# Inputs laid out in advance, and halves of turned tiles added by VectorE

## What was changed

All inputs arrive in the layout in which the products read them, several small ones joined in one array; the transposes of the gate matrix, of the weights and of x, and their copies, are left out. The tiles of two halves are turned as they are, and VectorE adds the halves. The routing weights of a part (6 or 3 tiles) are turned by one transpose, and lie in memory by tiles, so that the load for an expert's rows takes three pieces of 128 elements. In the last batch every second multiplication by the routing weights is VectorE's instead of GpSimd's. The list of turns is another one.

```diff
-            sp.dma_start(xin, x[0:1, :, :, :].rearrange("a o (t p) f -> p (a o t) f", p=P)).then_inc(x_in, 16)
+            for h in range(2):
+                sp.dma_start(x_rows[C * h:C * h + C, :], x[b:b + 1, :, :].rearrange("a c t -> (a c) t")).then_inc(x_in, 16)
...
-                    m = pe.transpose(PS[:, k, tile(i)], gate_rows[t % 4][:, tile(4 * h + i)], ident[:, :])
...
-            act.dma_start(gate_rows[t % 4], gamma[t * P:(t + 1) * P, :]).then_inc(p_g[t % 4], 16)
+            act.dma_start(gT[:, t, :], gamma[t * P:(t + 1) * P, :]).then_inc(p_g[t], 16)
...
-                    m = pe.transpose(PS[:, k, tile(t)], hi_lo_of(hi_lo, 4 * c + t), ident[:, :])
...
-                m = pe.matmul(PS[:, k, C * t:C * t + C], yT[:, tile(t)], fold[:, :], start=True, stop=True)
+                    m = pe.transpose(PS[:, k, tile(t)], yT[:, tile(4 * c + t)], ident[:, :])
...
-            dve.tensor_tensor(xin, PS[:, k, :].rearrange("p (t c) -> p t c", t=NTI), every(bo_row[:, :], NTI), ALU.add)\
+                dve.tensor_copy(xin[:, 4 * c:4 * c + 4, :], o[:, :, 0, :]).then_inc(y_half, 1)
+                dve.wait_ge(y_half, upto(y_half, c + 1))
+                dve.tensor_tensor(xin[:, 4 * c:4 * c + 4, :], xin[:, 4 * c:4 * c + 4, :], o[:, :, 1, :], ALU.add)\
...
-                    m = pe.matmul(PS[:, k, 66 * t:66 * t + C + 1], oT[:, tile(3 * c + t)], fold_a[:, :],
+                    m = pe.transpose(PS[:, k, tile(t)], oT[:, tile(3 * c + t)], ident[:, :])
...
+                step(dve.tensor_copy(att_s[:, :, 1:C + 1], o[:, :, 0, :]))
+                done()
+                dve.tensor_tensor(att_s[:, :, 1:C + 1], att_s[:, :, 1:C + 1], o[:, :, 1, :], ALU.add).then_inc(av_rows, 1)
                 dve.wait_ge(av_rows, upto(av_rows, c + 1))
+                dve.tensor_reduce(att_s[:, :, 0], att_s[:, :, 1:C], AX.X, ALU.add, negate=True)
+                step(dve.reciprocal(rden[:, cs, :], att_s[:, :, C:C + 1]))
...
-                m = pe.matmul(PS[:, k, C * t:C * t + C], oT_y[:, tile(3 * c + t)], fold[:, :], start=True, stop=True)
+                m = pe.transpose(PS[:, k, tile(t)], oT_y[:, tile(3 * c + t)], ident[:, :])
...
+                pe.transpose(PS[0:NE * part.m, k, 0:P], flat3(wt[:, part.ts, :]), ident[:, :]).then_inc(w_turned, 1)
-                    for t in range(3):
-                        m = pe.transpose(PS[0:NE, k, tile(t)], wt[:, 3 * c + t, :], ident[:, :])
...
-                    sp.dma_start(hid[p0:p1, u % HIDS, 0:WIDTH[c]],
-                                 w_rows[b, e:e + 1, c * CW:c * CW + WIDTH[c]].broadcast_to([p1 - p0, WIDTH[c]]))\
+                    sp.dma_start(hid[p0:p1, u % HIDS, :].rearrange("p (t q) -> p t q", t=3),
+                                 w_rows[b, 3 * c:3 * c + 3, e:e + 1, :].rearrange("t e q -> e t q").broadcast_to([p1 - p0, 3, P]))\
...
+                    if b == B - 1 and u % 2 == 0 and u:
...
+                        dve.tensor_tensor(hid[0:gv, v % HIDS, 0:wide], ring_y[0:gv, v % 4, 0:wide],
+                                          hid[0:gv, v % HIDS, 0:wide], ALU.mult).then_inc(e_hid_v, 1)
...
-        BEHIND = {"x": 0, "u": 20, "y": 76, "v": 75, "w": 61}
+        BEHIND = {"x": 0, "u": 53, "y": 77, "v": 92, "w": 75}
```

More of the change, by code:

```diff
@@ L69, in every @@
             return ap.unsqueeze(1).broadcast_to([ap.shape[0], n, ap.shape[1]])
-        ident = sb("ident", [P, P])
+        table_s = sb("table_s", [P, 608])
+        ident = table_s[:, 0:P]
         identr = sb("identr", [P, P], FR)
         above = sb("above", [P, P], FR)
-        cos = sb("cos", [P, NT, HD])
-        sin = sb("sin", [P, NT, HD])
-        tri = sb("tri", [P, NE * NE])
+        cos, sin = (table_s[:, P + NT * HD * i:P + NT * HD * (i + 1)].rearrange("p (t d) -> p t d", t=NT) for i in range(2))
+        tri, ln1_b, ln2_b = (table_s[:, 416 + 64 * i:480 + 64 * i] for i in range(3))
         gT = sb("gT", [P, NTI, T_IMG])
[L81 to L85, removed]
+        tok_s = sb("tok_s", [P, 4])
+        bq_c, bk_c, a_c, bo_c = (tok_s[:, i:i + 1] for i in range(4))
         nhalf = sb("nhalf", [P, 1])
         bv_row = sb("bv_row", [P, C])
-        ln1_b = sb("ln1_b", [P, C])
-        ln2_b = sb("ln2_b", [P, C])
         tq_s = sb("tq_s", [P, 2, P], FR)
@@ L133, in early_fusion_kernel @@
         att = first.take(P, 3, C)
+        att_s = first.take(P, 3, C + 1)
         second = Region(region, 2112)
@@ L189, in early_fusion_kernel @@
         PS = ctx.enter_context(nc.psum_tensor("PS", [P, 8, HALF], F32))
[L192 to L195, removed]
+        x_in = sem("x_in", 48)
+        x_hi = sem("x_hi", 2)
+        x_lo = sem("x_lo", 2)
         kq_sum = sem("kq_sum", 4)
@@ L205, in early_fusion_kernel @@
         y_cols = sem("y_cols", 2)
-        y_turned = sem("y_turned", 1)
-        y_biased = sem("y_biased", 1)
+        y_turned = sem("y_turned", 2)
+        y_half = sem("y_half", 2)
+        y_added = sem("y_added", 2)
         h_rows = sem("h_rows", 1)
@@ L411, in early_fusion_kernel @@
         p_w2_in = sem("p_w2_in")
-        p_g = [sem("p_g%d" % i) for i in range(4)]
+        p_g = [sem("p_g%d" % i) for i in range(NTI)]
         p_set = sem("p_set")
@@ L430, in early_fusion_kernel @@
-        gate_rows = [gates_flat[:, 0:T_IMG], gates_flat[:, T_IMG:2 * T_IMG],
-                     pair_y[:, :, :, :].rearrange("p a t c -> p (a t c)")[:, 0:T_IMG], region[:, 2112:2112 + T_IMG]]
-        stage = hi_lo_u[:, :, :, :].rearrange("p t a c -> p t (a c)")
+        p_ch_s = sem("p_ch_s")
+        COUNT = {"set": 0, "chain": 0, "setup": 0}
+        flat = xv[0:C, :, :].rearrange("p t c -> p (t c)")
+        tok_f, attn_k, tok_o = flat[:, 0:384], flat[:, 384:448], flat[:, 448:512]
+        stage = hi_lo_u[:, :, :, :].rearrange("p t a c -> p (t a c)")[:, 0:P].rearrange("p (a c) -> p a c", a=2)
@@ L433, in early_fusion_kernel @@
         ring_flat = ring_y[:, :, :].rearrange("p a b -> p (a b)")
[L434 to L437, removed]
+        wstage = [ring_flat[:, NG * P * i:NG * P * (i + 1)] for i in range(2)]
         flat_Y = Y[:, :, :].rearrange("p t c -> p (t c)")
-        above_f, qkv_f = flat_Y[:, 0:P], flat_Y[:, P:P + 256]
+        above_f, wo_f, rw_f, qkv_f = (flat_Y[:, a:b] for a, b in ((0, P), (P, P + C), (192, 200), (200, 456)))
@@ L458, in first_loads @@
[L458 to L463, removed]
+            sp.dma_start(stage, tok_w.rearrange("p (a c) -> p a c", a=2)).then_inc(p_tok, 16)
+            sp.dma_start(flat[:, 0:512], tok_a).then_inc(p_tok, 16)
+            load_x(sp, 0)
@@ L464, in first_loads @@
+            sp.dma_start(tok_s[:, :], tok_c).then_inc(p_tok_c, 16)
+            sp.dma_start(table_s[:, :], table).then_inc(p_id, 16)
             sp.wait_ge(p_set, 2)
             sp.dma_start(H[0:LAST, NTI, :], txt[0:1, :, :].rearrange("a t f -> (a t) f")).then_inc(x_in, 16)
[L467 to L482, removed]
@@ L519, in first_products @@
         def first_products(pe, banks):
[L520 to L538, removed]
+            k = Lender(banks, "first", 0).next()
+            pe.wait_ge(p_tok, 32)
+            banks.fill(k, p_dv, 1)
+            pe.matmul(PS[:, k, 0:C], tok_f[:, 0:P], tok_o, start=True, stop=True)
@@ new lines, in first_products, with link, parts @@
+            pe.matmul(PS[:, k, C:P], tok_f[:, P:2 * P], attn_k, start=True, stop=True)
+            pe.matmul(PS[:, k, P:P + C], tok_f[:, 256:384], tok_o, start=True, stop=True).then_inc(p_pe, 1)
+        def link(dve, ins, chain="chain"):
+            own = p_ch if chain == "chain" else p_ch_s
+            COUNT[chain] += 1
+            ins.then_inc(own, 1)
+            dve.wait_ge(own, COUNT[chain])
+        def parts(dve, w, cs, src, chain="chain"):
+            link(dve, dve.tensor_copy(w[:, 0, cs], src), chain)
@@ L558, in first_weights @@
-            dve.wait_ge(p_set, 4)
-            dve.wait_ge(p_pe, 2)
-            parts(dve, vo_s, slice(0, C), PS[:, 1, 0:C])
-            for h in range(2):
-                parts(dve, a_s, slice(C * h, C * h + C), PS[:, 1, C:P])
-            dve.tensor_copy(bv_row[:, :], PS[:, 1, P:P + C]).then_inc(p_dv, 1)
-        S_NAMES = ["gates"] * (2 * NTI) + ["consts", "heads"] + ["rows"] * 6 + ["down"] * 2 + ["ready"]
-        SETUP_BEFORE = {0: 4, 12: 4, 13: 1, 14: 1, 15: 1, 16: 1, 17: 1, 18: 1, 19: 1, 20: 1, 22: 1, 23: 1, 24: 1, 25: 1, 26: 1, 27: 1, 28: 1, 29: 1, 30: 1, 33: 1, 60: 1}
@@ L570, in groups_of @@
-        def groups_of(j):
-            return range(4 * (j % 3), min(4 * (j % 3) + 4, NG))
+            k = Lent("first", 0).next()
+            dve.wait_ge(p_tok, 32)
+            for w, i in ((tk_s, 1), (tq_s, 0)):
+                for h in range(2):
+                    parts(dve, w, slice(C * h, C * h + C), stage[:, i, :])
+            dve.wait_ge(p_set, 4)
+            dve.wait_ge(p_pe, 1)
+            parts(dve, vo_s, slice(0, C), PS[:, k, 0:C])
+            for h in range(2):
+                parts(dve, a_s, slice(C * h, C * h + C), PS[:, k, C:P])
@@ L624, in setup_scalar, with setup_tensor @@
```

(165 more changed lines are left out.)

203 lines of the change are left out of this document (57 added, 146 removed), and 16 rows, old and new, of the table TURNS_OF_A_BATCH.

## The program it belongs to

```python
q, k, v = x @ Wq + bq, x @ Wk + bk, x @ Wv + bv
y = einsum('bts,bsd->btd', d_gamma * einsum('btd,bsd->bts', q, k), v) @ Wo + bo
h = where(y >= 0, y, prelu_a * y)
h = concatenate([h, txt], axis=1)                    # (8, 1101, 64)
h = h + attn(layernorm(h))                           # softmax(q k^T / 8) x, Wq and Wk only
u = layernorm(h)
a = u + causal_rope_attention(rmsnorm(u, ln1_w)) @ wo.T
flat = rmsnorm(a, ln2_w)
weights = top 2 of softmax(flat @ router_w.T), normalized   # 8 experts
out = h + a + sum_e weights[e] * (silu(flat @ w1[e].T) * (flat @ w3[e].T)) @ w2[e].T
```

## Where the time went without the edit

| What | Value |
|---|---|
| time, median of 3 runs | 1391.33 us (1387.99 to 1393.51) |
| profiled execution, its own time | 1390.31 us |
| its span | 1388.6 us |
| mean granted TensorE clock | 0.981 |
| TensorE matmul busy | 1264.9 us, 91% |
| TensorE weight load busy | 924.0 us, 67% |
| VectorE busy | 951.5 us, 69% |
| ScalarE busy | 726.4 us, 52% |
| GpSimd busy | 606.5 us, 44% |
| DMA moved | 60.81 MB in 65384 packets |
| chain that ended last | PE 63%, DVE 13%, issue 7%, ACT 6%, POOL 5%, DMA 4% |

### Profiler output for the unedited kernel

One profiled execution on the slowest core, in us unless ns is written; L12 is line 12 of the kernel. 1 busy time (PEld: TensorE's weight loads), 2 busy tenths in 40 slices (PEclk: granted clock), 3 DMA queues, 4 the chain that ended last, 5 costly groups with the idle time before them and its releaser, 6 DMA issues.

```text
span 1388.6 us, 22776 instructions
## 1 busy us (share of the span) xinstructions
PE 1264.9 (91%) x8011; PEld 924.0 (67%) x8011; DVE 951.5 (69%) x2107; ACT 726.4 (52%) x1456; POOL 606.5 (44%) x624
## 2 busy tenths in 40 slices
PE   4686989899998999999999999999999999998876
PEld 3464657676776767676776767677676767666554
DVE  2444766796759867697658967597668967598253
ACT  3333356554665456554656456564656446552642
POOL 1601441466217651457216662367315652262244
PEclk9988999999999999999999999999999999999998
DMA  5100000320013100230012200230002200130032
GB/s 163 36 0 9 1 1 1 82 89 14 10 36 96 54 9 1 76 92 18 9 36 85 64 9 1 59 99 27 9 20 91 75 9 1 47 105 26 9 100 83
DMA packets 65384, 60.81 MB, mean 44 GB/s; under 512 B 30456, under 2 KB 64184, under 8 KB 65272
## 3 DMA queue, kind: packets, MB, share of 16 engines
q1 hardware_dynamic: 64120, 55.17, 13.9%
q10 hardware_dynamic: 1152, 4.19, 0.9%
HBM read 56.79 MB, written 2.55 MB: 43 GB/s over the span
## 4 chain that ended last, share of the span: by engine, by line
PE 63%; DVE 13%; issue 7%; ACT 6%; POOL 5%; DMA 4%; SPq 2%; POOLq 0%; DVEq 0%; ACTq 0%
PE PS L698 13%; PE PS L699 11%; PE PS L1326 6%; PE PS L1382 6%; PE PS L1364 5%; PE PS L837 4%; PE PS L759 4%; PE PS L1469 4%; PE PS L693 4%; DMA ring_y<-w_rows 3%; DVE ring_y L1820 2%; DVE nmp_y L1618 2%; ACT ring_y L1519 2%; POOL ring_y L1931 2%; DVE region L1169 2%
## 5 line engine op out<-in xcount | busy, mean ns | idle before, releaser
L1931 POOL TENSOR_TENSOR ring_y<-ring_y 128x384 f32<-128x384 f32 (+3 forms) x264 | 271.8, 1045 | 202.6 <-DVE ring_y L1820 139.6
L1519 ACT ACTIVATE ring_y<-PS 128x668 f32<-128x668 f32 (+5 forms) x288 | 182.2, 669 | 88.5 <-PE PS L1364 87.8
L1584 ACT ACTIVATE ring_y<-PS 128x384 f32<-128x384 f32 (+3 forms) x264 | 124.2, 476 | 147.0 <-PE PS L699 140.1
L1279 POOL TENSOR_TENSOR ring<-ring,gT 128x512 f32<-128x512 f32 x128 | 162.8, 1291 | 84.9 <-ACT ring L912 84.2
L1618 DVE TENSOR_REDUCE nmp_y<-PS 128x2 f32<-128x736 f32 (+4 forms) x176 | 168.9, 990 | 40.6 <-PE PS L1331 21.7
L698 PE MATMUL PS<-fT,w_s 128*128 128x384 f32 (+2 forms) x528 | 184.9, 352 | 1.2 <-DVE ring_y L1820 0.8
L699 PE MATMUL PS<-fT,w_s 128*128 128x384 f32 (+2 forms) x528 | 173.7, 331 | 0.0
L1820 DVE TENSOR_TENSOR ring_y<-PS,ring_y 128x384 f32<-128x384 f32 (+3 forms) x264 | 136.8, 530 | 38.8 <-ACT ring_y L1584 35.2
L1326 PE MATMUL PS<-kT,qT 128*128 128x368 f32 (+5 forms) x480 | 144.0, 380 | 10.3 <-DVE ring_y L1820 5.5
L1364 PE MATMUL PS<-qT,kT 128*128 128x334 f32 (+2 forms) x576 | 138.0, 333 | 5.3 <-ACT ring_y L1519 3.3
L698 PE MATMUL PS<-qa,ka 128*128 128x384 f32 (+2 forms) x344 | 133.9, 391 | 1.2 <-ACT qb L941 0.6
(11 more groups left out here) (239 smaller groups left out, 2593.8 us busy)
## 6 DMA issues: line engine op xcount, KB each, us to landing
ring_y<-w_rows SPq DMA_DIRECT2D x48, 192.0 KB
ring_y<-w_rows SPq DMA_DIRECT2D x24, 167.0 KB
ring_y<-w_rows SPq DMA_DIRECT2D x16, 189.0 KB
ring_y<-w_rows SPq DMA_DIRECT2D x16, 186.0 KB
ring_y<-w_rows SPq DMA_DIRECT2D x16, 135.0 KB
ring_y<-w_rows SPq DMA_DIRECT2D x16, 132.0 KB
ring_y<-w_rows SPq DMA_DIRECT2D x16, 129.0 KB
qp<-in_L_tok_d_gamma_batched ACTq DMA_DIRECT2D x4, 512.0 KB, 4.4
```

Source lines behind the costliest of these rows:

```text
L1279: pool.tensor_tensor(ring[:, n % 6, :], ring[:, n % 6, :], gT[:, n % NTI, half(n // NTI)], ALU.mult)\
L1519: act.activation(heads_of(u // 2)[0:key, :, p, keep:WIDTH[c]], PS[0:key, k:k + 2, keep:WIDTH[c]], ACT.Exp, scale=HD ** -0.5).then_inc(bx_e ...
L1584: act.activation(ring_y[0:GW[g], u % 4, 0:wide], PS[0:GW[g], k, 0:wide], ACT.Silu).then_inc(e_silu, 1)
L1931: pool.tensor_tensor(hid[0:gw, u % HIDS, 0:wide], ring_y[0:gw, u % 4, 0:wide], hid[0:gw, u % HIDS, 0:wide], ALU.mult)\
```

## A guess before measuring

It took TensorE to bound the kernel for most of its time. From 1391 us it took off 34 in the batches and 25 at the start and added 12 at the end: 1344 us, range 1308 to 1382.

## Measured

Run time went up by 3.6%.

The changed kernel takes 1439.66 us (median of 4 runs, 1437.14 to 1442.15); the kernel before, run beside it, takes 1389.66 us. The ratio is 1.0356, with a 95% interval of 1.0325 to 1.0388: slower by 3.6%, about 50 us.

What follows compares the result with a forecast made beforehand.

Steps and rivals of the forecast that it cites:

- 12 us more: At the end: 12 us added for expert steps waiting on routing-weight loads in 512 B pieces and for the stages' longer stagger.
- the batches were to give back 34 us: In the batches: 44 us saved on TensorE, of which 10 us counted as lost to waits, entered as 34 us less.
- TensorE's saving, 44 us: On TensorE over the batches: cheaper folds 23 us, transposes of x gone 11.6, fewer routing-weight transposes 9.5; together 44 us.
- The 10 us allowed for such waits: In the batches: 10 of the 44 us counted as lost to short VectorE chains behind the turned tiles.
- The start, 25 us forecast: At the start: inputs already turned bring the first folded tiles off TensorE at 35 us instead of 59.6, 25 us less.
- a fold done at 35 us: At the start: the estimated time the first folded tiles leave TensorE with inputs already turned, against 59.6 us before.
- strongest way to the other side: Piece loads take twice as long: last nine expert-step groups wait 8 us more each, 72 instead of 12, 1404 us; slower: 0.09.
- VectorE's additions, about 5 us a batch: On VectorE in each batch: an estimated gain of about 5 us of work, with some 42 us of room per 160 us stretch.

## Review

### Why the prediction was wrong

The forecast was 1344 us, 1308 to 1382; the kernel took 1439.66, on the other side of the time before.

**The main cause: two parts that had little to do with the folds, and a saving that shortened nothing.** Of the 50 us that the changed kernel is slower, 36 come from two parts. With the loads of the routing weights in one piece again it took 1418.0 us instead of 1439.7; with the list of turns and the stage lags of the kernel before put back as well, 1401.4. The loads are 20 to 23 us of it, the order 13 to 16. On the steps of the kernel before the order costs more: the new list and lags alone, put into the kernel before, took that one from 1388.3 to 1425.9 us (ratio 1.0268).

**The step that failed.** The forecast took TensorE as what bounds the kernel, so that what TensorE no longer does shortens each batch, and it put the new order of turns at nothing there: it has the order only in the "12 us more" at the end, as a longer stagger. Measured from one batch's mixer result to the next's, the batches were to give back 34 us and cost 25. That is 59 of the 96 us between forecast and result; the start accounts for 23 more and the end for 14. The order is not the whole of it: with the old order and loads in one piece the batches still took 9 us more than before, where the forecast had 34 less.

**TensorE's saving, 44 us, would shorten the batches: the mechanism of the saving was right, that it shortens a batch was wrong.** The folds, the transposes of x and those of the routing weights together went from 79.7 us (20.3 + 20.4 + 15.2 + 11.6 + 12.2) to 39.6 (12.7 + 13.1 + 9.2 + 4.6), so 40 us left TensorE. But a batch went from 154.3 to 157.9 us. TensorE's idle time per batch (from 530 to 1000 us, some three batches) rose from 5.6 to 9.5 us, and the rest of its work ran in part at the lower clock (mean granted clock from 530 to 1000 us 0.97, 1.00 before), so that its busy time per batch stayed at 148.4 us. TensorE busy for 96% of a stretch did not mean that less work on it makes a shorter batch: in a fixed order it comes earlier to tiles that VectorE has not finished. What the new order does to them shows in the traces: one addition of VectorE, of 288 columns, took 3.50 to 3.58 us in six of the eight batches when the new order was put alone into the kernel before, and 0.45 us in all of them in the old order. GpSimd multiplied through nearly all of that time, and TensorE's waits behind it came to 2.4 us in the batch that was read. In the changed kernel it took 3.64 us, in six batches too. No run moved this addition alone. Even with the old order and loads in one piece, TensorE was busy for 3.0 us less per batch and idle for 4.3 us more, and a batch took 155.6 us. The 10 us allowed for such waits in all batches was too little: there, as idle time, they are 7 x 4.3 = 30 us.

**The lower clock is a companion, not a shown cause.** The trace of the changed kernel, in two windows of 10 us (busy us by engine, TensorE first; clock, DMA share, GB/s), shows how it comes:

```profile
580.00:590.00 10.00, 6.63 (x35) 4.44 (x33) 9.03 (x22) 5.63 (x9) 7.62 (x7) 0.96 0.38 94
590.00:600.00 10.00, 9.45 (x55) 7.50 (x54) 8.84 (x22) 5.83 (x15) 4.96 (x6) 0.86 0.49 107
```

TensorE was busy for 6.63 of 10 us, and then a part of the next 10 us ran at 1.2 GHz. The Trainium skill, "TensorE: Matmul & The Clock Gate", Part 1, knows these two levels and says that the array is throttled by default and released by activity; this trace agrees in that the lower level comes behind a stretch with pauses. With the longest of these pauses, 2.1 us, partly filled by idle transposes, the mean clock in the middle was 0.99, but the kernel took 1436.9 us, no difference that its interval shows.

**The start, 25 us forecast, gave 2.4.** Work was taken off it, as said, but TensorE's transposes were not what set its end. In the changed kernel the chain that ended last begins so (start us, length, what):

```profile
4.42 11.91 DMA H<-in_txt
16.36 0.64 ACT xb L753
...
31.39 2.49 POOL ring L1153 x2
...
39.62 12.77 POOL ring L1153 x9
...
55.21 1.06 PE PS L635 x4
```

The first split of x waits for a text tile of 19 KB that is loaded while the gates' 4 MB are on their way; it starts at 16.4 us, where it started at 23.05 before, so some 7 us were won there. Then GpSimd's 16 multiplications by the gates set the pace: they start from 28.7 to 51.1 us at 1.45 us each (median), before from 34.6 to 54.4 at 1.29, and leave 3 us of the gain. Before, too, they ran nearly back to back, some 21 us from the first start to the last end; a fold done at 35 us, as forecast, would have needed them to begin at about 10 us (an estimate from these times), before the text tile had landed. The forecast never asked which engine would be next once the transposes were gone; this was read from the traces and not tried.

**The end, 12 us slower forecast, came to 25.9.** Direction right, size off. The cause named, longer waits for loads in short pieces, was right: they cost 22.1 of it (273.7 us to the end, 251.6 with one piece). But the forecast's strongest way to the other side priced it as transfers that take twice as long, 72 us, and that is more than what happened: the first 13 loads of the last part took 22.0 us from the first issue to the last landing on the chain (1356.6 to 1378.6 us), 16.6 before (1326.5 to 1343.1). The time shows at the issue, which took up to 5.83 us for one instruction where it had been 1.97, and GpSimd waited 64.8 us for these loads instead of 8.3. The Trainium skill, "DMA: Bandwidth & Descriptors", Specifications, gives 512 B as the least size of a transfer for full rate, by which these pieces would still move at it. The queue's rows don't agree: 59.48 MB took 17.2% of the engines' span with the pieces, 57.30 MB took 13.7% with the loads in one piece, so the engines moved about a fifth less in each busy us.

**VectorE's additions, about 5 us a batch, would cost little: right, as far as tried.** With products with folding matrices put back in their place the changed kernel took 1448.1 us, 8 to 10 us more, and VectorE was busy for 33 us less, 4 a batch. In all VectorE's busy time rose by 88 us, 11 a batch; the rest was not in the forecast.

What stays open: 13 us, by which the changed kernel with the order and the loads of before is slower than the kernel before (1401.4 against 1388.4 us). The trace puts 9 of it in the batches, with TensorE's waits for the split of x and of the second block's tiles, which were not there or shorter before; no run took these waits away one by one, nor the other parts of the change (inputs laid out in advance, the routing weights turned at once, VectorE's share of the last batch's multiplications). Nor were the additions tried in the old order. Why the new order makes a batch longer is read from the traces too, and was not tried.

### What to carry to other kernels

In a kernel whose engines follow one fixed order of steps, a new order is a change of its own, and on the old steps it can be timed alone; an order that fits one set of steps need not fit another. Compare the duration of the same instruction in both traces, too: an order can put it beside work of another engine that makes it longer. A bottleneck engine that is busy for 96% of the time gives back work taken from it only as far as what feeds it comes sooner too. When a load is cut in pieces, look at how long its issue takes, and at the stretch in which nothing else hides it.

### What was not expected of the hardware

With loads of nearly the same bytes in three pieces of 512 B instead of one of 1,536, the time showed at the issue and not behind it: one instruction took up to 5.83 us instead of 1.97 (median 389 ns against 343), while the chain waited 4.9 to 5.9 us for a landing behind a last issue, 7.6 to 10.4 before. The mean clock of TensorE in the middle rose from 0.97 to 0.99 with 8 idle transposes a batch, without a shorter batch. And an addition of VectorE took 3.5 us instead of 0.45 under a run of GpSimd's multiplications, and ended 0.3 us behind them in each of six batches.
